# Cross-attention and a top-1 mixture of experts on one core: which rounds carry the shared FFN's chunks, and where GELU's table is loaded

## Chip, cores, metric

One core of one Trainium2 chip. The metric is the device time of one execution in microseconds (us), the median of several runs. The page and the rows come from one execution recorded by the hardware profiler.

## What is computed

`x` is 64 x 128 x 128 (64 batches of 128 tokens of width 128), the context is 64 x 77 x 128. In short:

```python
x = x + xattn(ctx, ctx, layernorm(x))       # one head: softmax(q k^T / sqrt(128)) v, then Wo
h = layernorm(x)
shared = (gelu(h @ w1s) * (h @ w2s)) @ w3s  # 128 -> 512 -> 128, every token
idx = argmax(h @ Wg)                        # one of 8 experts for each token
final = (gelu(h @ W1[idx]) * (h @ W2[idx])) @ W3[idx]
x = x + shared + final
```

## The kernel before

The 64 batches are worked in 16 groups of four. A prologue takes groups 0 and 1 part of the way, then a Python loop runs rounds `i = 2` to `15`, written out in full. Each engine executes its own list in order; semaphores tie the lists together. Nothing is moved by a scheduler: the order is the order of the code, and the two tables `QUOTA` and `HALVES` say how much side work each round gets.

Round `i` does three things at once. It computes the attention scores of group `i`. It finishes attention, residual, second layer norm, expert choice and list positions of group `a = i - 1`. And it works on the shared FFN, cut in chunks: chunk `n` is a quarter of the 512 inner columns of one group of tokens (four chunks per group, three groups short of all by the end of the loop, so 52 chunks). `QUOTA[i]` chunks fall into round `i`. A chunk is `up(n)` on TensorE (three matmuls for the gate, three for the up half, into one pair of banks), `gelu(n)` on ScalarE and `inner(n)` (gate times up) on VectorE. The gate matmuls of chunk n+1 wait for `gelu(n)`, the up matmuls for `inner(n)`. `down(d)` with `d = i - 3` is the FFN's second matmul for a whole group, from round 3 to round 14, in two halves near the round's end.

TensorE's list in a round: first `up`; `attend(a)`; second `up`; `scores(i)`; `values(i)`; third `up`; `rank(a)`; a fourth `up` if there is one; half of `down`; `transpose_n2(a)`, which waits for the normed rows that VectorE writes in `norm2(a)`; `transpose_probs(i)`; the other half of `down`; `finish_count(a)`; `transpose_in(i+1)`; `keys(i+1)`.

ScalarE's list in a round: `evac_keys(i)`, `evac_x(i)` (copies out of PSUM), `gelu` of the first two chunks, `evac_values(i)`, `gelu` of the third, a one-element Exp into the tile `warm` which brings Exp's table in, `exponentials(i)`, `evac_hi(a)`, `evac_probs(i)`, and `gelu` of a fourth chunk if there is one. GELU and Exp lie in different tables; the build puts an ACT_TABLE_LOAD ahead of the first instruction that needs the other one. The copies need no particular table. `attend(i)` of the next round waits for `evac_keys(i+1)`.

GpSimd's list in a round: `to_lists(i-4)` (four scatters of rows to the expert lists), `rstd2(a)` (the reciprocal deviation that `norm2(a)` waits for), the first `split` of the round, `rstd1` and `norm1` of group i+2, `number_rows(a)`, the other splits. The last groups' `to_lists` are moved up (`is_late`). A `split(n)` turns half an expert's fp32 weights (128 x 512) into a high and a low part, a CAST and a subtraction; there are 16, `HALVES[i]` of them in round `i`, of which SyncE loads the source `raw` with `load_half(n)`, after that round's `load_x` and `load_ctx`. In rounds 2 and 3 the first split also waits for `n2_ready`, the end of `norm2(a)`.

After round 15 come tails of the shared FFN, the tables of the routed part, the padding of the lists (SyncE and ScalarE write it once VectorE has given `pads_ready`, which follows `norm2(15)` in its list), and then the routed part, 41 tiles of tokens, which starts when SyncE has read the first rows back.

Names in the rows: L1134 `transpose_n2`, L1105 `scores`, L1125 `attend`, L1151 to L1153 `up`, L1168 `rank` and `finish_count`, L1078 `keys`, L583 `gelu`, L633 the Exp into `warm`, L559 `evac_keys`, L607 `evac_probs`, L770 `norm2`, L761 the last step of `choose` (`oh`, bf16), L809 `inner`, L466 the subtraction of `split`, L471 and L474 `rstd2`, L494 `to_lists`, L325 `load_half`.

Of the kernel before, what the change touches and what calls it, by code (L numbers as in the profile page):

```python
# [12 lines left out]
ACT = mybir.ActivationFunctionType  # L13
# [28 lines left out]
LAST_BANKS = (1, 5, 6, 7)  # L42
NOWHERE = 4 * TOK
SIDE_PADS = 2
QUOTA = (0,) * 2 + (4,) * 10 + (3,) * 4
HALVES = (2,) * 4 + (1,) * 8 + (0,) * 4

Step = namedtuple("Step", "n lap slot")

# [22 lines left out]
def chunks(i):  # L72
    first = sum(QUOTA[:i])
    return range(first, first + QUOTA[i])


def halves(i):
    first = sum(HALVES[:i])
    return range(first, first + HALVES[i])

# [5 lines left out]
def xattn_moe(nc, x, ctx_t, keys_in, values_in, w1s, w2s, w3s, W1, W2, W3, out):  # L86
# [5 lines left out]
    with ExitStack() as stack:  # L92
        def sb(name, shape, dt=F32):
            return stack.enter_context(nc.sbuf_tensor(name, shape, dt))
# [31 lines left out]
        ones_f = sb("ones_f", [P, 1])  # L126
# [20 lines left out]
        with ExitStack() as early:  # L147
            def eb(name, shape, dt=F32):
                return early.enter_context(nc.sbuf_tensor(name, shape, dt))
# [33 lines left out]
            warm = eb("warm", [P, 1])  # L183
# [70 lines left out]
        def laps(g, ring):  # L254
            return g // ring + 1

        def score_bank(g):
            return bank[1] if g == 1 else bank[4]
# [139 lines left out]
        def _(pool):  # L398
# [33 lines left out]
            def norm1(g):  # L432
                pool.wait_ge(T.nb1_ready, g + 1)
                if g >= 2:
                    pool.wait_ge(T.xnT_ps, g - 1)
                for j in range(G):
                    last = nc.gpsimd.tensor_scalar(b4(xn[g % 2][:, :])[:, j, :], res[:, g * G + j, :],
                                                   rs1[g % 2][:, j:j + 1], nb1[g % 2][:, j:j + 1], ALU.mult, ALU.add)
                last.then_inc(T.xn_ready, 1)
# [20 lines left out]
            def split(n):  # L460
                base = n // 2 * 4 * F + n % 2 * 2 * F
                hi = w12[:, base:base + F]
                pool.wait_ge(raw_loaded[n % 2], 16 * laps(n, 2))
                nc.gpsimd.tensor_copy(hi, raw[n % 2][:, :]).then_inc(T.half_hi, 1)
                pool.wait_ge(T.half_hi, n + 1)
                nc.gpsimd.tensor_tensor(w12[:, base + F:base + 2 * F], raw[n % 2][:, :], hi.bitcast(F32), ALU.subtract  # L466
                                        ).then_inc(T.half_split, 1)
# [37 lines left out]
                split(n)  # L505
            rstd1(3)
            norm1(3)
            split(3)
            for i in range(2, NG):
                if i >= 4:  # L510
                    to_lists(i - 4)
# [31 lines left out]
        def _(act):  # L543
# [11 lines left out]
            def evac_keys(g):  # L555
                act.wait_ge(T.kT_ps, g + 1)
                if g >= 1:
                    act.wait_ge(T.scores_ps, g)
                nc.scalar.copy(kT[:, :].rearrange("p (g c) -> p g c", g=G)[:, :, 0:K],  # L559
                               xy[:, 0:G * K].rearrange("p (g c) -> p g c", g=G)).then_inc(T.kT_sb, 1)  # L560

            def evac_x(g):
                act.wait_ge(T.xnT_ps, g + 1)
                if g >= 1:
                    act.wait_ge(T.scores_ps, g)
                nc.scalar.copy(xnT[:, :], bank[0][:, :]).then_inc(T.xnT_sb, 1)

            def evac_values(g):
                act.wait_ge(T.v_ps, g + 1)
                if g >= 1:  # L570
                    act.wait_ge(T.att_ps, g)
                if g == 1:
                    nc.scalar.copy(vb[0:K, 0:2 * VC], bank[2][0:K, 0:2 * VC])
                    nc.scalar.copy(vb[0:K, 2 * VC:], bank[3][0:K, 0:2 * VC]).then_inc(T.v_sb, 1)
                    return
                nc.scalar.copy(vb[0:K, :].rearrange("p (h c) -> p h c", h=2),
                               xy[0:K, :].rearrange("p (h c) -> p h c", h=2)[:, :, 0:2 * VC]).then_inc(T.v_sb, 1)

            def gelu(n):
                act.wait_ge(T.gate_ps, n + 1)  # L580
                if n >= 2:
                    act.wait_ge(T.inner_ready, n - 1)
                nc.scalar.activation(sge[n % 2][:, :], shared_banks(n)[0][:, :], ACT.Gelu).then_inc(T.gelu_done, 1)  # L583

            def exponentials(g):
                act.wait_ge(T.nmax_ready, g + 1)
                act.wait_ge(T.lgx_ready, g + 1)
                if g >= 1:
                    act.wait_ge(T.prT_ps, g)
                    act.wait_ge(T.xy_read, g)  # L590
                for j in range(G):
                    last = nc.scalar.activation(pr[:, j * SC:j * SC + K], score_bank(g)[:, j * KC:j * KC + K],
                                                ACT.Exp, bias=nmx[:, j:j + 1], scale=1.0,
                                                accum_out=pr[:, j * SC + K:j * SC + SC])
                last.then_inc(T.exp_done, 1)

            def evac_hi(g):
                act.wait_ge(T.n2T_ps, g + 1)
                if g >= 2:
                    act.wait_ge(T.up_ps, NK * (g - 1))  # L600
                nc.scalar.copy(shi[g % 2], bank[7]).then_inc(T.hi_ready, 1)

            def evac_probs(g):
                act.wait_ge(T.prT_ps, g + 1)
                if g >= 1:
                    act.wait_ge(T.att_ps, g)
                nc.scalar.copy(prT[0:SC, :], score_bank(g)[0:SC, :]).then_inc(T.prT_sb, 1)  # L607
# [15 lines left out]
            for i in range(2, NG):  # L623
                a = i - 1
                if i > 2:
                    evac_keys(i)
                    evac_x(i)
                for n in chunks(i)[0:2]:
                    gelu(n)
                evac_values(i)  # L630
                for n in chunks(i)[2:3]:
                    gelu(n)
                nc.scalar.activation(warm[:, :], ones_f[:, :], ACT.Exp)  # L633
                exponentials(i)
                evac_hi(a)
                evac_probs(i)
                for n in chunks(i)[3:]:
                    gelu(n)

# [756 lines left out]
```

## Time and profile before

| | us |
|---|---|
| runs | 448.86, 448.61, 452.63 (median 448.86) |
| the profiled execution | 448.0 |
| its span, first to last instruction | 446.2 |
| TensorE busy in it | 420.3 (94%) |
| VectorE, ScalarE, GpSimd busy | 290.8, 263.6, 246.7 |
| mean granted TensorE clock | 0.997 of 2.4 GHz |

A row of the timeline gives the start, the duration, engine, line, operation, output and inputs, a count, and in brackets the idle time of the engine before it with what ended it. Times are from the span's start. The rounds lie between about 26 and 225 us, the routed part after 248 us.

### The profile page before, as it was taken

To read this page: it belongs to the slowest core of one execution; us is meant where nothing else is said; L and a number is where in the kernel's file an instruction comes from. 1 tells how busy PE (TensorE), PEld (TensorE's weight loads), DVE (VectorE), ACT (ScalarE), POOL (GpSimd) and SP (SyncE) were. 2 spreads that over 40 slices of the span, in tenths; PEclk is the share of its full clock that TensorE was granted. 3 is DMA by queue.
4 is the path that set the end of the run, shared out by engine and by line. 5 is a ranking of instruction groups with operands and counts; after the bars stand their busy time and mean duration, and the time that the engine had idled before them with its cause. 6 is when DMAs were issued, how large, how long until landed. Compare 5 with 4: busy or idle time off the path is not lost. (4 is left out here: it accounts for less than half of the span.)

```text
span 446.2 us, 10323 instructions
## 1 busy us (share of the span) xinstructions
PE 420.3 (94%) x3187; PEld 382.7 (86%) x3187; DVE 290.8 (65%) x819; ACT 263.6 (59%) x475; POOL 246.7 (55%) x388
## 2 busy tenths in 40 slices
PE   8887989999999999999789899999999999999993
PEld 7765878888898888888677899999999999999983
DVE  2786676667756776566667566666667666566653
ACT  2546645665657655665634376666666766767720
POOL 6887588677777778667673033433524433434340
PEclk9999999999999999999999999999999999999998
DMA  8132231233213431273125333223223223221006
GB/s 254 54 90 68 85 110 53 63 105 111 67 67 86 109 111 42 81 217 113 65 84 142 114 94 87 82 59 92 74 76 94 61 83 90 66 83 43 12 21 189
DMA packets 36012, 40.14 MB, mean 90 GB/s; under 512 B 4086, under 2 KB 29432, under 8 KB 35968
## 3 DMA queue, kind: packets, MB, share of 16 engines
q1 hardware_dynamic: 28464, 25.51, 21.1%
q0 software_dynamic: 5344, 12.63, 8.0%
q10 hardware_dynamic: 2160, 1.47, 1.1%
q8 instruction: 21, 0.34, 0.3%
q14 instruction: 23, 0.19, 0.1%
HBM read 24.60 MB, written 15.44 MB: 90 GB/s over the span
## 5 line engine op out<-in xcount | busy, mean ns | idle before, releaser
L535 POOL DMA_INDIRECT y<-row_buf,res x61 | 59.2, 970 | 89.7 <-DVE row_buf L924 81.1
L654 ACT CAST w_t<-w 128x1024 fp32r x82 | 85.3, 1044 | 9.1 <-issue 7.1
L494 POOL DMA_INDIRECT token_rows<-stage,pos x64 | 64.2, 1003 | 25.1 <-issue 22.9
L1286 PE MATMUL bank<-xh,w_t 128*128 128x256 f32 x240 | 72.3, 301 | 0.0
L662 ACT ACTIVATE sge<-bank 128x512 f32<-128x512 f32 x71 | 42.4, 597 | 50.6 <-PE bank L1288 48.5
L1288 PE MATMUL bank<-xh,w_t 128*128 128x256 f32 x240 | 67.5, 281 | 0.0
L1287 PE MATMUL bank<-xl,w_t 128*128 128x256 f32 x240 | 67.4, 281 | 0.0
L809 DVE TENSOR_TENSOR sg<-sge,bank 128x512 f32<-128x512 f32 x64 | 43.8, 684 | 33.2 <-PE bank L1153 17.9
L583 ACT ACTIVATE sge<-bank 128x512 f32<-128x512 f32 x64 | 38.4, 600 | 45.2 <-PE bank L1153 36.9
L905 DVE TENSOR_TENSOR sg<-sge,bank 128x512 f32<-128x512 f32 x60 | 41.1, 686 | 34.2 <-ACT sge L662 34.1
L1151 PE MATMUL bank<-parts_s,w 128*128 128x512 f32 x128 | 57.6, 450 | 5.5 <-ACT sge L583 4.3
L1162 PE MATMUL bank<-w,sg 128*128 128x128 f32 x480 | 58.8, 276 | 0.0
L1162 PEld LDWEIGHTS bank<-w,sg 128*128 128x128 f32 x480 | 56.8, 192 | 1.0
L1153 PE MATMUL bank<-parts_s,w 128*128 128x512 f32 x128 | 50.5, 394 | 0.0
L1152 PE MATMUL bank<-parts_s,w 128*128 128x512 f32 x128 | 50.1, 392 | 0.0
L1286 PEld LDWEIGHTS bank<-xh,w_t 128*128 128x128 f32 x240 | 45.3, 189 | 0.7 <-DVE sg L913 0.6
L1287 PEld LDWEIGHTS bank<-xl,w_t 128*128 128x128 f32 x240 | 45.4, 189 | 0.0
L1288 PEld LDWEIGHTS bank<-xh,w_t 128*128 128x128 f32 x240 | 45.2, 188 | 0.0
L1319 PE MATMUL bank<-res,sg 128*128 128x128 f32 x328 | 43.3, 275 | 0.1
L1319 PEld LDWEIGHTS bank<-res,sg 128*128 128x128 f32 x328 | 40.7, 191 | 1.7 <-DVE sg L918 0.5
L1151 PEld LDWEIGHTS bank<-parts_s,w 128*128 128x128 f32 x128 | 24.0, 188 | 18.0 <-issue 7.6
L899 DVE COPY res<-w 128x512 f32 x41 | 18.5, 452 | 22.9 <-issue 17.5
(187 smaller groups left out, 860.7 us busy)
## 6 DMA issues: line engine op xcount, KB each, us to landing
res<-token_rows SPq DMA_DIRECT2D x30, 257.0 KB, 2.8
res<-x SPq DMA_DIRECT2D x16, 256.0 KB, 4.1
raw<-L_ffn_W SPq DMA_DIRECT2D x16, 256.0 KB, 3.8
cxT<-ctx_t SPq DMA_DIRECT2D x16, 154.0 KB, 2.8
res<-token_rows SPq DMA_DIRECT2D x11, 128.5 KB, 2.1
token_rows<-padding SPq DMA_DIRECT2D x8, 128.5 KB
token_rows<-stage,pos POOLq DMA_INDIRECT x64, 3.3
res<-y SPq DMA_DIRECT2D x4, 256.0 KB, 3.5
```

Source lines behind the costliest of these rows:

```text
L494: nc.gpsimd.indirect_dma_start(rows, bass.IndirectOffsetOnAxis(ap=pos[g % 4][:, j:j + 1], axis=0), stage[g % STAGES][:, j * ROW:(j + 1) * ...
L535: nc.gpsimd.indirect_dma_start(out_rows, bass.IndirectOffsetOnAxis(ap=row_in[t.slot][:, j, 2 * D:ROW].bitcast(I32), axis=0), row_out[t.slo ...
L654: nc.scalar.copy(w12_t[t.slot % 2][:, w * 2 * F:(w + 1) * 2 * F], w12[:, bass.ds(e * (4 * F) + w * 2 * F, 2 * F)].bitcast(F32)).then_inc(T ...
L809: nc.vector.tensor_tensor(into[:, k * 512:(k + 1) * 512], sge[n % 2][:, :], shared_banks(n)[1][:, :], ALU.mult).then_inc(T.inner_ready, 1)
L1151: mm(dst, hi, shi[s % 2], start=True, stop=False)
L1152: mm(dst, hi, slo[s % 2], start=False, stop=False)
L1153: mm(dst, lo, shi[s % 2], start=False, stop=True).then_inc(done, 1)
L1162: last = mm(bank[1][:, j * D:(j + 1) * D], sg[g % 2][:, k * 512 + j * P:k * 512 + (j + 1) * P], w3[:, (E * NK + k) * D:(E * NK + k + 1) * ...
L1286: mm(dst, hi, xh[q][:, :], start=True, stop=False)
L1287: mm(dst, hi, xl[q][:, :], start=False, stop=False)
L1288: last = mm(dst, lo, xh[q][:, :], start=False, stop=True)
L1319: last = mm(bank[5 + j][:, 0:D], gg[t.slot % 2][:, k * wide + j * P:k * wide + (j + 1) * P], w3_t[t.slot % 2][:, k * D:(k + 1) * D], start ...
```

## The change

Round 2 gets three chunks where it had four, round 12 four where it had three; the sum stays 52. So rounds 3 to 12 have four chunks and rounds 2 and 13 to 15 three, and the chunks from number 3 to 39 are worked one slot later, those from 40 on where they were. In each round of three chunks a one-element GELU is added behind `evac_probs(i)`. `split(3)`, which stood ahead of round 2 behind `norm1(3)`, becomes round 2's first split, behind `rstd2(1)` and the wait for `n2_ready`; the next ones follow one place later, and round 12 gets one. `load_half` moves along with them on SyncE.

```diff
-QUOTA = (0,) * 2 + (4,) * 10 + (3,) * 4
-HALVES = (2,) * 4 + (1,) * 8 + (0,) * 4
+QUOTA = (0,) * 2 + (3,) + (4,) * 10 + (3,) * 3
+HALVES = (2, 1, 2, 2) + (1,) * 9 + (0,) * 3
...
             rstd1(3)
             norm1(3)
-            split(3)
             for i in range(2, NG):
...
                 exponentials(i)
                 evac_hi(a)
                 evac_probs(i)
+                if not chunks(i)[3:]:
+                    nc.scalar.activation(warm[:, :], ones_f[:, :], ACT.Gelu)
                 for n in chunks(i)[3:]:
                     gelu(n)
```

ScalarE, from the end of round 2 into round 3, before (`parts_s<-xy` is `evac_hi(1)`, `prT<-bank` is `evac_probs(2)`, `sge<-bank` a `gelu`, `kT<-xy` `evac_keys(3)`, `row_buf<-bank` `evac_x(3)`):

```order
L601 CAST parts_s<-xy 128x512 [waits n2T_ps]
L607 COPY prT<-bank 78x512 [waits att_ps,prT_ps]
L583 ACT_TABLE_LOAD [waits inner_ready]
L583 ACTIVATE sge<-bank 128x512 [waits gate_ps]
L559 COPY kT<-xy 128x4x77 [waits scores_ps,kT_ps]
```

And in the changed kernel:

```order
L600 CAST parts_s<-xy 128x512 [waits n2T_ps]
L606 COPY prT<-bank 78x512 [waits att_ps,prT_ps]
L637 ACT_TABLE_LOAD
L637 ACTIVATE warm<-ones_f 128x1
L558 COPY kT<-xy 128x4x77 [waits scores_ps,kT_ps]
```

The table load stays where it was; the chunk's `gelu` behind it has become a one-element one, and chunk 3's real `gelu` now follows the two copies of round 3.

ScalarE, from the end of round 13 into round 14, before (the same names, groups 13 and 14):

```order
L607 COPY prT<-bank 78x512 [waits att_ps,prT_ps]
L559 COPY kT<-xy 128x4x77 [waits scores_ps,kT_ps]
L566 COPY row_buf<-bank 128x512 [waits scores_ps,xnT_ps]
L583 ACT_TABLE_LOAD [waits inner_ready]
L583 ACTIVATE sge<-bank 128x512 [waits gate_ps]
```

And in the changed kernel:

```order
L606 COPY prT<-bank 78x512 [waits att_ps,prT_ps]
L637 ACT_TABLE_LOAD
L637 ACTIVATE warm<-ones_f 128x1
L558 COPY kT<-xy 128x4x77 [waits scores_ps,kT_ps]
L565 COPY row_buf<-bank 128x512 [waits scores_ps,xnT_ps]
```

The load has moved from behind the two copies of the next round to ahead of them.

GpSimd, at the start of round 2, before (`w<-raw` and `w<-raw,w` are a split, `ve_1` and `rs_1<-ve_1,neghalf` are `rstd2(1)`):

```order
L464 CAST w<-raw 128x512 [waits raw_loaded1]
L466 TENSOR_TENSOR w<-raw,w 128x512 [waits half_hi]
L471 TENSOR_SCALAR ve_1<-st_1 128x4 [waits stats2]
L474 TENSOR_TENSOR rs_1<-ve_1,neghalf 128x4 [waits ve2_ready]
L464 CAST w<-raw 128x512 [waits raw_loaded0,n2_ready]
```

And in the changed kernel:

```order
L471 TENSOR_SCALAR ve_1<-st_1 128x4 [waits stats2]
L474 TENSOR_TENSOR rs_1<-ve_1,neghalf 128x4 [waits ve2_ready]
L464 CAST w<-raw 128x512 [waits raw_loaded1,n2_ready]
L466 TENSOR_TENSOR w<-raw,w 128x512 [waits half_hi]
```

One split has gone from ahead of `rstd2(1)`, and the first split behind it is now number 3.

## Rows read from the trace of the kernel before

**Rows 1.** Waits of TensorE: us in total, times, longest.
```profile
PE xy L1134 <- DVE stage L770: 5.6, 6, 2.3
PE bank L1151 <- ACT sge L583: 4.3, 5, 1.6
```

**Rows 2.** Timeline, TensorE, end of round 2 and start of round 3.
```profile
32.62 0.40 PE L1153 MATMUL bank<-parts_s,w 128*128 128x512 f32 x1
33.78 0.19 PE L1168 MATMUL bank<-oh,tri 128*128 128x32 bf16 x1 [0.76 <-DVE oh L761]
36.55 0.66 PE L1134 MATMUL xy<-identwg,stage 128*128 128x128 f32 x4 [0.55 <-DVE stage L770]
...
40.36 0.47 PE L1151 MATMUL bank<-parts_s,w 128*128 128x512 f32 x1 [1.62 <-ACT sge L583]
...
44.15 1.02 PE L1105 MATMUL bank<-kT,row_buf 128*128 128x85 f32 x8
```

**Rows 3.** Timeline, ScalarE, end of round 2.
```profile
34.27 0.20 ACT L633 ACTIVATE warm<-ones_f 128x1 f32<-128x1 f32 x1
...
38.33 1.28 ACT L583 ACT_TABLE_LOAD   x1
39.62 0.60 ACT L583 ACTIVATE sge<-bank 128x512 f32<-128x512 f32 x1
```

**Rows 4.** Timeline, VectorE: round 2, then one row of round 3.
```profile
32.61 1.11 DVE L761 TENSOR_TENSOR oh<-is_best,win 128x32 bf16<-128x32 f32 x1
...
34.32 0.66 DVE L809 TENSOR_TENSOR sg<-sge,bank 128x512 f32<-128x512 f32 x1
...
35.39 1.10 DVE L770 TENSOR_SCALAR stage<-res,st,rs 128x128 f32<-128x128 f32 x4
...
46.99 0.19 DVE L761 TENSOR_TENSOR oh<-is_best,win 128x32 bf16<-128x32 f32 x1
```

**Rows 5.** Timeline, GpSimd, round 2: the subtraction of split 3.
```profile
32.40 1.27 POOL L466 TENSOR_TENSOR w<-raw,w 128x512 fp32r<-128x512 f32 x1
```

**Rows 6.** Timeline, TensorE, round 12 and start of round 13.
```profile
174.82 1.02 PE L1105 MATMUL bank<-kT,row_buf 128*128 128x85 f32 x8
...
180.52 0.66 PE L1134 MATMUL xy<-identwg,stage 128*128 128x128 f32 x4 [0.38 <-DVE stage L770]
...
187.49 0.47 PE L1151 MATMUL bank<-parts_s,w 128*128 128x512 f32 x1 [0.68 <-ACT sge L583]
...
188.96 1.02 PE L1105 MATMUL bank<-kT,row_buf 128*128 128x85 f32 x8
```

**Rows 7.** Timeline, ScalarE, start of round 13.
```profile
184.53 0.42 ACT L559 COPY kT<-xy 128x308 f32<-128x308 f32 x1 [2.26 <-PE xy L1078]
...
185.46 1.28 ACT L583 ACT_TABLE_LOAD   x1
```

**Rows 8.** Timeline, GpSimd: `rstd2` of groups 14 and 15.
```profile
218.84 0.20 POOL L471 TENSOR_SCALAR ve<-st 128x4 f32<-128x4 f32 x1 [0.69 <-DVE st L742]
...
231.64 0.24 POOL L471 TENSOR_SCALAR ve<-st 128x4 f32<-128x4 f32 x1
```

**Rows 9.** Timeline, TensorE: the routed part's first transpose.
```profile
248.68 0.41 PE L1272 MATMUL xy<-identwg,res 128*128 128x128 f32 x2 [1.35 <-DMA res<-token_rows]
```

**Rows 10.** Timeline, SyncE's queue, round 2: weight halves 4 and 5.
```profile
32.04 1.99 SPq L325 DMA_DIRECT2D raw<-L_ffn_W  x2
```

**Rows 11.** The page's DMA issues: count, KB each, us from issue to landing.
```profile
raw<-L_ffn_W SPq DMA_DIRECT2D x16, 256.0 KB, 3.8
```

**Rows 12.** Timeline, TensorE: the scores of rounds 11 and 15.
```profile
160.53 1.02 PE L1105 MATMUL bank<-kT,row_buf 128*128 128x85 f32 x8
...
217.26 1.02 PE L1105 MATMUL bank<-kT,row_buf 128*128 128x85 f32 x8
```

**Rows 13.** Timeline, VectorE, round 4: `norm2(3)`.
```profile
64.58 2.49 DVE L770 TENSOR_SCALAR stage<-res,st,rs 128x128 f32<-128x128 f32 x4 [1.34 <-POOL rs L474]
```

**Rows 14.** Stretches: width, PE, PEld, DVE, ACT, POOL busy, granted clock, DMA.
```profile
218.00:226.00 8.00, 5.74 (x44) 4.93 (x44) 5.52 (x20) 6.27 (x15) 6.06 (x9) 1.00 0.21 75
```

## The prediction

> **What bounds the kernel now.** First the page: TensorE is busy for 94% of the span, so a change pays only where TensorE waits, or where a stretch is bound by another engine. Then TensorE's waits [rows 1]: the two longest sums are 5.6 us for the rows of `norm2` and 4.3 us for a `gelu`. Then the timeline at the two places that the diff touches.
>
> *Round 2.* The third `up` ends at 33.02; `rank` waits 0.76 for `oh`, `transpose_n2` starts at 36.55 after 0.55 of waiting, and the first `up` of round 3 waits 1.62 for chunk 3's `gelu`; round 3's scores start at 44.15 [rows 2]. That `gelu` is late because the table load runs 38.33 to 39.61 between `evac_probs` and it [rows 3]. `oh` takes 1.11 where the same instruction takes 0.19 one round later [rows 4], and it ends at 33.72 with GpSimd's subtraction of split 3, 32.40 to 33.67 [rows 5]: the split holds it.
>
> *Rounds 12 to 15.* With three chunks, the round's end has no `gelu` that would bring the table in, so the load comes behind the next round's copies, 185.46 [rows 7], and the second `up` of round 13 waits 0.68 for that `gelu` although TensorE is through with `attend` [rows 6].
>
> *What starts the routed part.* The chain of waits runs through GpSimd here: `rstd2(14)` waits 0.69 for VectorE, then two groups of scatters follow, then `rstd2(15)` at 231.64 [rows 8], `norm2(15)`, the padding and the read of the first rows; TensorE stands 1.35 before 248.68 [rows 9]. A gain in the rounds counts only if this chain comes forward too.
>
> **The change, part by part.** I call T the start of `transpose_n2` in a round and give everything as earlier or later than before.
>
> *Split 3 leaves the place ahead of `rstd2(1)`.* `oh` costs 0.19 again. VectorE then comes to `inner(2)` before the third `up` has ended at 33.02, so this sets its start: about 33.06. From `inner(2)` to `norm2(1)` it is 1.07 (34.32 to 35.39 [rows 4]), so `norm2(1)` starts at 34.14 and not at 35.39, and ends at 35.24. T of round 2 becomes about 35.30, 1.25 earlier, and by then the fourth `up` is gone from ahead of it, so TensorE stands still from 33.1 to 35.3. The split itself now waits for `n2_ready` and for its data. Its load goes out behind the context of round 2, in the place where number 4 went, 32.04 [rows 10], and lands some 3.8 later [rows 11], 35.9. GpSimd then does split 3, `rstd1(4)`, `norm1(4)` and split 4 until 43.8, and `rstd2(2)` until 45.1 (from split 3's start the list takes 9.2, an estimate from the same instructions). `norm2(2)` wants it some 4.5 after the scores of round 3 (T is 5.70 behind the scores [rows 6] and `norm2` starts 1.16 ahead of T [rows 2, 4]), 46.0 by the time below. So 0.9 of slack is left: cost nothing. Beyond it each us of a late load would go to T of round 3.
>
> *Round 2 with three chunks and the one-element GELU.* From T it is 1.78 to the load [rows 2, 3]. Load 1.28; the one-element GELU is not in the trace, and its nearest kin, the one-element Exp, takes 0.20 [rows 3], so it costs between nothing and 0.2 and I take 0.1; then the two copies and the real `gelu`: 0.93 from the first copy to what comes behind the second [rows 7], less about 0.15 since a `gelu` overlaps its predecessor's end where a load does not, plus 0.60. That ends at T + 4.6 = 39.9, and the second `up` of round 3 starts 0.14 later, 40.0. `attend(2)` needs `evac_keys(3)`, done at T + 3.6 = 38.9, where TensorE arrives at 38.7: 0.2 of waiting, swallowed by the longer one. Scores come 1.47 after the second `up` (187.49 to 188.96 [rows 6]): 41.5, where they were at 44.15, 2.65 earlier. I take off 0.2, because `inner(3)` now stands directly ahead of `residual(2)` and makes VectorE late by this much for the fourth `up`. **Gain 2.45**, with one chunk (about 1.45 of TensorE) still to be paid for.
>
> *Rounds 3 to 11* keep their shape with the chunk numbers moved by one; each dependence (`down`, the two `sg` buffers, `evac_hi`) is met by the first chunk of a round where it was met by the last of the round before. **0**.
>
> *Round 12 with four chunks.* A four-chunk round takes 14.29 from scores to scores (160.53 [rows 12] to 174.82); round 12 with three takes 14.14 (174.82 to 188.96 [rows 6]). **Loss 0.15**: the chunk goes almost entirely into what TensorE waited. Its split is hidden as in the rounds before it.
>
> *Rounds 13 and 14 with the table loaded early.* Round 12 of before is a three-chunk round that begins with GELU's table in place: T at 5.70 after its scores [rows 6]. Behind T, load and one-element instruction end at T + 3.2; `evac_keys` cannot start before T + 4.01, because it stands 2.26 waiting for TensorE's `keys` [rows 7]. So the load vanishes in that wait. `gelu` then ends at T + 5.4, the modelled end of `attend` is T + 6.3 (187.49 less the wait of 0.68), and since matmuls that don't wait start before the modelled end of the one in front, I take T + 6.05 for the second `up` and T + 7.5 for the scores. A round is then 13.2. The two from 188.96 [rows 6] to 217.26 [rows 12] took 28.30, and will take 26.4: **gain 1.9** (by the modelled end it would be 1.4).
>
> *Round 15.* No copies stood ahead of the next `gelu`, so its load was early already; the one-element instruction only adds **0.1**. GpSimd's chain comes forward too: `rstd2(14)` gains the 0.69 it waited [rows 8] on top of the 3.25 that T of round 14 has gained. That is 3.9, much the same as on TensorE's side, where the sum is 2.45 - 0.15 + 1.9 - 0.1 = 4.1. I take **4.0** for the start of the routed part, which itself is untouched.
>
> The profiled execution would go from 448.0 to 444.0 (span 446.2 to 442.2). The median of the runs lies 0.9 above the profiled one, so I forecast **444.9**.
>
> A price that a page disputes: the row gives a table load 1.28 and the `gelu` behind it starts 0.01 later [rows 3]. The Trainium skill, ScalarE: Activation LUTs, section What ACT_TABLE_LOAD costs, counts 1.28 for the load plus 1.38 for a drain, 2.66 for every switch. By it the load in round 2 would end 1.4 later and the gain would shrink to about 2.6. The row decides, but the one-element form behind this load is not in the trace, hence a small chance for it below.
>
> **The rivals.**
> - *The gain stops at GpSimd.* If GpSimd sets the pace of rounds 13 to 15, `rstd2(15)` comes forward by what round 2 gave less round 12, 2.3, and a little of the wait: 2.6 in all, 446.3. For it: from one `rstd2` to the next, with two groups of scatters between, it is 12.8 [rows 8], and I want rounds of 13.2. Against it: `rstd2(14)` waited for VectorE, not the reverse. Chance 0.2, with the page's drain case (446.3) in it.
> - *A collision ends.* `norm2(3)` took 2.49 instead of 1.1, after 1.34 of waiting for GpSimd [rows 13], since a split ran into it. If GpSimd comes to round 4 a little earlier or later against VectorE, up to 1.4 more is gained: 443.5. For it: GpSimd's list of rounds 2 and 3 is what I move. Against: GpSimd and the loads move by nearly the same amount. Chance 0.2.
> - *The clock falls, slower.* TensorE now stands for 2.2 us in round 2, shortly after the stretch of small filler matmuls. If the granted clock went to its lower level, every us of work there costs another; from 4 us of TensorE work at 1.2 GHz on the gain is gone, and a whole round (14 us) would give 455. Against it: the longest wait now is 2.3 [rows 1], and its stretch shows the clock at 1.00 [rows 14]. Chance 0.04.
> - *The diff does nothing to the time*, because the routed part's start hangs on loads or scatters that don't move: 448.9. Nothing on the chain has a fixed time. Chance 0.04.
>
> My forecast (444.9, its own range 444.0 to 445.8) has 0.52.
>
> **How the numbers follow.** The range takes in the collision's end and the GpSimd rival with its low bound (2.0 of gain left): 443.2 to 447.0. About 1% (4.5 us) is what a measurement of this kernel can tell from no change, and my forecast lies just short of it: faster by over 1% needs under 444.4. That is the collision rival and a third of the forecast's own range, 0.37; slower 0.04; the rest within 1%, 0.59.
>
> **What would show it.** After: `oh` of round 2 at 0.2 us; T of round 2 at 35.3; a load on ScalarE at 37.1 and scores of round 3 at 41.5 to 41.7; 14.3 from scores 12 to 13, 13.2 for each of the next two; no wait for a `gelu` in rounds 13 to 15; `rstd2(15)` at 227.6; the first routed transpose at 244.7. I am wrong if T of round 3 waits for `rstd2(2)`, if a load takes over 2 us, or if the routed start moves by less than the scores of round 15 (4.1).

## The result

| | before | after |
|---|---|---|
| runs, side by side | 450.83 (20 runs, 448.61 to 454.51) | 447.54 (20 runs, 442.88 to 451.21) |
| the profiled execution | 448.0 | 445.48 |
| its span | 446.2 | 443.7 |
| mean granted TensorE clock in it | 0.997 | 0.988 |

The ratio of the times is 0.9914, with a 95% interval of 0.9888 to 0.9939: the changed kernel is 0.9% faster, 3.9 us. It leaves out the four runs of the changed kernel that lie more than 1.5% above its fastest (before has none so far up); with all 20 runs of each the medians of the table give 0.9927, 3.3 us. The prediction, 444.9 against 448.86, was a ratio of 0.9912. In absolute numbers the median of all 20 lies 0.5 above the range, that of the 16 (446.76) just inside it: the kernel before itself runs 2.0 us above its first three runs when it is timed 20 times. The profiles differ by only 2.5.

The page of after: header, TensorE's row, and the granted clock in 40 slices. Slices 20 and 23 show an 8, more on which below; the last slice shows one before the change too.

```profile
span 443.7 us, 10327 instructions
...
PE 421.6 (95%) x3187; PEld 385.2 (87%) x3187; DVE 289.0 (65%) x819; ACT 264.1 (60%) x479; POOL 247.2 (56%) x388
...
PEclk9999999999999999999899899999999999999998
```

TensorE's waits, after (us in total, times, longest):

```profile
PE xy L1135 <- DVE stage L771: 6.7, 5, 2.4
PE xy L1273 <- DMA res<-token_rows: 2.1, 1, 2.1
...
PE bank L1152 <- ACT sge L582: 0.3, 1, 0.3
```

Against [rows 1], 4.0 us of waiting for `gelu` are gone and 1.1 more stand ahead of `transpose_n2` (L1135). TensorE's timeline, after, round 2 and the start of round 3, then the scores of rounds 5 and 6, which answer to [rows 2]:

```profile
32.86 0.19 PE L1169 MATMUL bank<-oh,tri 128*128 128x32 bf16 x1
35.38 0.65 PE L1135 MATMUL xy<-identwg,stage 128*128 128x128 f32 x4 [2.26 <-DVE stage L771]
39.21 1.17 PE L1126 MATMUL xy<-vb,prT 78*128 78x136 f32 x8 [0.26 <-ACT kT L558]
41.61 1.02 PE L1106 MATMUL bank<-kT,row_buf 128*128 128x85 f32 x8
...
70.79 1.02 PE L1106 MATMUL bank<-kT,row_buf 128*128 128x85 f32 x8
85.41 1.02 PE L1106 MATMUL bank<-kT,row_buf 128*128 128x85 f32 x8
```

ScalarE, after, the same place, which answers to [rows 3]:

```profile
37.15 1.28 ACT L637 ACT_TABLE_LOAD   x1
38.44 0.20 ACT L637 ACTIVATE warm<-ones_f 128x1 f32<-128x1 f32 x1
38.55 0.40 ACT L558 COPY kT<-xy 128x308 f32<-128x308 f32 x1
39.33 0.61 ACT L582 ACTIVATE sge<-bank 128x512 f32<-128x512 f32 x1
```

VectorE, after, round 2, and `norm2(3)` in round 4, which answer to [rows 4] and [rows 13]:

```profile
32.28 0.19 DVE L762 TENSOR_TENSOR oh<-is_best,win 128x32 bf16<-128x32 f32 x1
33.12 0.69 DVE L810 TENSOR_TENSOR sg<-sge,bank 128x512 f32<-128x512 f32 x1
34.22 1.10 DVE L771 TENSOR_SCALAR stage<-res,st,rs 128x128 f32<-128x128 f32 x4
...
62.07 1.11 DVE L771 TENSOR_SCALAR stage<-res,st,rs 128x128 f32<-128x128 f32 x4 [1.38 <-POOL rs L474]
```

TensorE, after, from round 12 to the routed part, which answers to [rows 6], [rows 9] and [rows 12]:

```profile
170.95 1.02 PE L1106 MATMUL bank<-kT,row_buf 128*128 128x85 f32 x8
...
185.22 1.02 PE L1106 MATMUL bank<-kT,row_buf 128*128 128x85 f32 x8
...
191.64 0.65 PE L1135 MATMUL xy<-identwg,stage 128*128 128x128 f32 x4 [1.11 <-DVE stage L771]
...
199.15 1.02 PE L1106 MATMUL bank<-kT,row_buf 128*128 128x85 f32 x8
...
212.59 1.02 PE L1106 MATMUL bank<-kT,row_buf 128*128 128x85 f32 x8
...
218.46 1.11 PE L1135 MATMUL xy<-identwg,stage 128*128 128x128 f32 x4 [2.45 <-DVE stage L771]
...
245.11 0.41 PE L1273 MATMUL xy<-identwg,res 128*128 128x128 f32 x2 [2.14 <-DMA res<-token_rows]
```

GpSimd, after: split 3, round 13's first scatter and `rstd2(12)`, `rstd2(15)`, which answer to [rows 8]:

```profile
35.38 0.61 POOL L464 CAST w<-raw 128x512 fp32r<-128x512 f32 x1 [2.01 <-DVE stage L771]
...
184.11 1.09 POOL L494 DMA_INDIRECT token_rows<-stage,pos  x1 [0.16 <-issue]
...
189.38 1.05 POOL L474 TENSOR_TENSOR rs<-ve,neghalf 128x4 f32<-128x4 f32 x1
...
227.30 0.22 POOL L471 TENSOR_SCALAR ve<-st 128x4 f32<-128x4 f32 x1
```

**Where the time went in the profiles.** I cut each profile at the scores of rounds 2 and 15, the first routed transpose and the last matmul. `a1_after` is a second profile of the changed kernel, taken with the experiments; the mean clock here is that of the profiled execution.

| us | to scores 2 | scores 2 to 15 | to routed start | routed part | end | span | clock |
|---|---|---|---|---|---|---|---|
| before | 29.69 | 187.57 | 31.42 | 190.11 | 7.41 | 446.2 | 0.997 |
| after | 29.69 | 182.90 | 32.52 | 191.72 | 6.87 | 443.7 | 0.988 |
| after, again (a1) | 30.01 | 184.07 | 32.81 | 190.12 | 7.19 | 444.2 | 0.996 |

The rounds give 4.67 in the first profile of after. From scores to scores that is 2.54 in round 2, 1.40 in round 4 (16.10 before, 14.70 after), -0.30 in round 5 (14.32, then 85.41 - 70.79 = 14.62), -0.13 in round 12, 0.29 and 0.64 in rounds 13 and 14, and 0.23 in all the others. Then 1.1 are lost between round 15 and the routed part and 1.6 within the routed part. The second profile has round 4 at 16.06 again and the routed part at 190.12. So these two, 1.40 and 1.61, come and go from one execution to the next and can't be put down to the change.

### The profile page after: what moved, and what is told of

The parts are those of the page before. It is cut to its first block and busy times, and to the rows that moved or that the text cites. A ratio compares the mean times of both kernels' runs of the same rounds, so it can differ in the third digit from the quotient of the medians.

```text
span 443.7 us, 10327 instructions
## 1 busy us (share of the span) xinstructions
PE 421.6 (95%) x3187; PEld 385.2 (87%) x3187; DVE 289.0 (65%) x819; ACT 264.1 (60%) x479; POOL 247.2 (56%) x388
## 3 DMA queue, kind: packets, MB, share of 16 engines
q10 hardware_dynamic: 2160, 1.47, 1.1%
## 5 line engine op out<-in xcount | busy, mean ns | idle before, releaser
L1163 PE MATMUL bank<-w,sg 128*128 128x128 f32 x480 | 60.1, 280 | 0.0
L1163 PEld LDWEIGHTS bank<-w,sg 128*128 128x128 f32 x480 | 58.2, 195 | 1.1
```

What stands on the lines that cost most here:

```text
L1163: last = mm(bank[1][:, j * D:(j + 1) * D], sg[g % 2][:, k * 512 + j * P:k * 512 + (j + 1) * P], w3[:, (E * NK + k) * D:(E * NK + k + 1) * ...
```

## The experiments

Each kernel is the changed one but for the edit shown, and computes all of the reference. Three parts can be taken back apart: the table `QUOTA`; the table `HALVES` with `split(3)`; and the one-element GELU. Ratios are against the kernel before, run beside each, with the 95% interval. The runs were made in three groups, each on one chip: first the four kernels right below; then the changed kernel again, no split, the filler and the pads first; last no chunks and the other three with filler. Before has a median of 449.12, 451.14 and 450.99 in them, so between groups only ratios can be compared.

### Each part alone

**The split alone** (`e1_split_only`), and **the split with the chunks** (`e4_no_gelu`):

```diff
-QUOTA = (0,) * 2 + (3,) + (4,) * 10 + (3,) * 3
+QUOTA = (0,) * 2 + (4,) * 10 + (3,) * 4
                 evac_probs(i)
-                if not chunks(i)[3:]:
-                    nc.scalar.activation(warm[:, :], ones_f[:, :], ACT.Gelu)
```

`e1_split_only` has both pieces of this diff, `e4_no_gelu` only the second.

> Only the move of split 3 (with the list of splits and loads that goes with it); four chunks in round 2 and three in round 12 as before, no one-element GELU. Theory A (the gain adds up from places: oh and norm2(1) in round 2, the chunk moved to round 12, the early table load in rounds 13 and 14): oh of round 2 takes 0.2 us, transpose_n2 of round 2 starts at 35.3 to 35.4, the scores of round 3 at about 42.9 (1.2 earlier than before's 44.15). In rounds 12 and 13 split 15 makes GpSimd's scatters start later, so up to 0.7 is given back there. Total 0.5 to 1.2 us faster, or 1.9 to 2.6 if the stretched norm2(3) of round 4 (2.49 us before, 1.11 after) also goes with the split. Theory B (the split is only a bystander, the gain of rounds 2 and 3 is the chunk's): transpose_n2 stays at 36.5 because the fourth chunk stands ahead of it, total 0.

> The changed kernel without the one-element GELU (split 3 moved and QUOTA changed). Theory A: round 2 as in the changed kernel up to transpose_n2 (35.4), then the load stands behind the copies, scores of round 3 at about 42.0 (changed kernel 41.6); rounds 13 and 14 at 14.1 to 14.3 instead of 13.9 and 13.4. The scores of round 15 come about 1.2 to 1.5 us later than in the changed kernel (212.59). Total 2 to 3 us faster than before. Rival (the one-element GELU gives nothing because GpSimd binds rounds 13 to 15): less than 0.6 us later.

**The one-element GELU alone** (`e2_gelu_only`), and **the chunks alone** (`e3_quota_only`): in both, the split goes back.

```diff
-HALVES = (2, 1, 2, 2) + (1,) * 9 + (0,) * 3
+HALVES = (2,) * 4 + (1,) * 8 + (0,) * 4
...
             norm1(3)
+            split(3)
             for i in range(2, NG):
```

`e2_gelu_only` has the old `QUOTA` besides, `e3_quota_only` lacks the one-element GELU.

> Only the one-element GELU in the rounds of three chunks, which here are 12 to 15; split 3 and QUOTA as before. Theory A: the waits for a gelu at the start of rounds 13, 14 and 15 (0.68, 0.59, 0.59 before) vanish and each of the three rounds gets 0.6 to 1.0 shorter from scores to scores (14.14, 14.22, 14.08 before); total 1.8 to 2.7 us faster at the scores of round 15, and a little less at the end. Rival (GpSimd's scatters set the pace there): the time goes into transpose_n2's wait for norm2, and less than 1 us arrives at rstd2(15).

> Only QUOTA: three chunks in round 2, four in round 12; split 3 where it was, no one-element GELU. Theory A: transpose_n2 of round 2 stays near 36.5 (norm2(1) is held by oh and the split, not by the chunk), the table load now stands behind the two copies of round 3, scores of round 3 at about 43.2, 1.0 earlier; round 12 costs 0.15 more. Total 0.5 to 1.0 us faster. Theory B (the chunk alone carries rounds 2 and 3): scores of round 3 at 41.6, total 2.3 us faster.

Measured:

| | median | ratio | scores 2 to 15 | round 2 | rounds 12, 13, 14 |
|---|---|---|---|---|---|
| before | | | 187.57 | 14.46 | 14.14, 14.22, 14.08 |
| split alone | 448.09 | 0.9972 (0.9950 to 0.9995) | 186.53 | 13.28 | 14.12, 14.22, 14.08 |
| GELU alone | 445.31 | 0.9921 (0.9896 to 0.9945) | 184.75 | 14.48 | 13.20, 13.19, 13.19 |
| chunks alone | 448.91 | 1.0000 (0.9979 to 1.0021) | 187.66 | 14.56 | 14.27, 14.09, 14.08 |
| split and chunks | 448.05 | 0.9984 (0.9958 to 1.0011) | 187.89 | 13.78 | 14.25, 14.10, 14.07 |

TensorE, GELU alone: the scores of rounds 12 and 15, three rounds apart.

```profile
176.60 1.02 PE L1107 MATMUL bank<-kT,row_buf 128*128 128x85 f32 x8
...
216.18 1.02 PE L1107 MATMUL bank<-kT,row_buf 128*128 128x85 f32 x8
```

Three rounds in 39.58, 13.2 each: the prediction's price for such a round, 13.2, is right, and an instruction that takes 0.1 of ScalarE (38.44 to 38.55 above) brings nearly the whole gain of the change. The two kernels with the new `QUOTA` stayed below what I had expected of them: 0.5 to 1.0 us for the chunks alone, where the ratio leaves nothing, and 2 to 3 us for split and chunks, where it leaves 0.7.

The split alone, TensorE in round 2: scores and T.

```profile
31.01 1.02 PE L1104 MATMUL bank<-kT,row_buf 128*128 128x85 f32 x8
...
36.70 0.66 PE L1133 MATMUL xy<-identwg,stage 128*128 128x128 f32 x4 [0.55 <-DVE stage L769]
```

T comes 5.69 after the scores, where before has 36.55 - 29.69 = 6.86 [rows 2]: 1.17 earlier (the scores of round 2 stand at 29.69 in before, from the table above). `oh` of round 2 takes 0.19 in this and the eight other profiles in which split 3 has moved, and 1.11 in the five in which it has not: what held it was the split. The chunks alone, TensorE at the same places, and then a stretch behind T (columns as in [rows 14]):

```profile
30.15 1.02 PE L1105 MATMUL bank<-kT,row_buf 128*128 128x85 f32 x8
...
36.90 0.66 PE L1134 MATMUL xy<-identwg,stage 128*128 128x128 f32 x4 [2.51 <-DVE stage L770]
...
44.71 1.02 PE L1105 MATMUL bank<-kT,row_buf 128*128 128x85 f32 x8
```

```profile
36.00:42.00 6.00, 5.10 (x25) 4.30 (x26) 2.25 (x9) 4.11 (x13) 4.66 (x10) 0.72 0.17 52
```

T stays where it was (6.75 after the scores), and the missing chunk has become 2.51 of waiting. What there was to gain behind T, where no `gelu` of a fourth chunk is waited for, is gone with the clock: 0.72 in the stretch, and 7.81 from T to the next scores where before has 7.60. The same befell split and chunks together (clock 0.66 from 36 to 41 us): 13.78, where the sum of the two should have been under 13.3. That profile also has a round 7 of 15.21 instead of 14.3, because `norm2(6)` took 2.49 there beside a split, as `norm2(3)` does in round 4.

### The changed kernel once more, and without one part

**As it is** (`a1_after`), **without the split** (`e5_no_split`, the second diff above), and **without the chunks** (`e9_no_quota`, the line `QUOTA` of the first).

> The changed kernel once more, beside the three below on one chip. Theory A: 3 to 4.5 us faster than before in the runs; its profile shows the same starts of the rounds up to the scores of round 15 (212.6 within 0.5), and where a wait of TensorE of 2.1 us or more stands (rounds 2 and 15, the start of the routed part), the granted clock may or may not fall behind it.

> The changed kernel with split 3 back at its old place and the old list of splits, so that round 12 has none. Theory A: transpose_n2 of round 2 at 36.5, scores of round 3 at about 42.8 (1.2 later than the changed kernel's 41.6), but transpose_n2 of round 13 waits less than the changed kernel's 1.11 for norm2, because the scatters of round 13 start earlier, and round 13 takes 13.2 to 13.4 instead of 13.9. Total 0.5 us behind the changed kernel, or 1.9 if norm2(3) is stretched again. Rival (the wait in round 13 has nothing to do with split 15): round 13 keeps 13.9.

> The changed kernel with QUOTA as before: split 3 moved and the one-element GELU in rounds 12 to 15, four chunks in round 2 and three in round 12. Theory A (places add up): scores of round 2 to scores of round 3 take 13.3 us (as with the split alone), rounds 13 to 15 start 13.2 to 13.6 after one another, scores of round 2 to scores of round 15 take 183.7 to 184.3 (before 187.57, the changed kernel 182.90 and 184.07 in two profiles). So QUOTA alone is worth nothing within 0.3, and the time is the changed kernel's or, since no wait of 2.3 us is left in round 2, up to 1 us better. Rival (QUOTA carries a part of the gain): 1 us or more behind the changed kernel.

| | median | ratio | mean clock of the runs | scores 2 to 15 | round 2 | rounds 12, 13, 14 |
|---|---|---|---|---|---|---|
| a1 | 446.06 | 0.9904 (0.9873 to 0.9934) | 0.993 | 184.07 | 11.94 | 14.83, 13.19, 13.43 |
| no split | 450.12 | 0.9973 (0.9944 to 1.0003) | 0.982 | 186.30 | 15.11 | 14.26, 13.20, 13.21 |
| no chunks | 446.95 | 0.9914 (0.9881 to 0.9946) | 0.996 | 185.45 | 13.29 | 13.20, 14.35, 13.19 |

Two things follow. First, without the chunks the kernel is as fast as with them, within the intervals (its profile even holds one more stretched `norm2`, in a round 7 of 15.25). Second, leaving the split out seems to cost 0.7% (3 us, where I had expected 0.5), more than twice what the split gives alone; the clock of that kernel is the lowest of all.

The rounds 12 to 14 hold a miss of mine. Every kernel in which the GELU is early and round 12 has *no* split has its three-chunk rounds at 13.2. With the split in round 12, round 13 takes 13.93 (after), 14.35 (no chunks), but 13.19 in a1. GpSimd and VectorE in the kernel without the chunks, then in the one without the split, at the same place (first scatter of round 13, `rstd2(12)`, `norm2(12)`):

```profile
188.01 1.09 POOL L494 DMA_INDIRECT token_rows<-stage,pos  x1 [0.17 <-issue]
...
193.29 1.05 POOL L474 TENSOR_TENSOR rs<-ve,neghalf 128x4 f32<-128x4 f32 x1
...
194.38 1.11 DVE L771 TENSOR_SCALAR stage<-res,st,rs 128x128 f32<-128x128 f32 x4 [1.06 <-POOL rs L474]
```

```profile
186.74 1.09 POOL L494 DMA_INDIRECT token_rows<-stage,pos  x1 [2.14 <-issue]
...
192.02 1.05 POOL L474 TENSOR_TENSOR rs<-ve,neghalf 128x4 f32<-128x4 f32 x1
...
194.35 1.11 DVE L772 TENSOR_SCALAR stage<-res,st,rs 128x128 f32<-128x128 f32 x4
```

Without a split in round 12 GpSimd stands 2.14 ahead of the scatters and `norm2(12)` waits for nothing. With it GpSimd comes straight from the split (0.17), and `norm2(12)` waits 1.06 for `rstd2(12)`. In the profile of after the same wait is 0.65, and TensorE's ahead of `transpose_n2` 1.11, as shown above.

How late the scatters are hangs on one more thing, the landing of the split's weight half. The six profiles with an early GELU and a split in round 12 (the kernels with filler and with the pads first come below):

| us | from the load's issue to the split's start | first scatter ahead of the scores of round 13 | rounds 12, 13 |
|---|---|---|---|
| pads first | 4.79 | 1.02 | 14.26, 14.03 |
| after | 4.70 | 1.11 | 14.27, 13.93 |
| a1 | 4.19 | 2.22 | 14.83, 13.19 |
| filler | 3.73 | 2.10 | 14.25, 13.19 |
| no chunks | 4.08 | 0.70 | 13.20, 14.35 |
| no chunks, filler | 3.95 | 0.91 | 13.27, 14.16 |

Behind a four-chunk round 12, a half that lands early enough hides the split entirely; behind a three-chunk one it is late in both profiles. The 14.83 of a1 comes from the round before, whose split the kernel before has too: GpSimd waited for a load issued at 160.70, and `norm2(11)` then waited 1.15 for `rstd2(11)` and took 1.47.

```profile
165.94 0.61 POOL L464 CAST w<-raw 128x512 fp32r<-128x512 f32 x1 [2.54 <-DMA raw<-L_ffn_W]
```

### The clock

**A filler in TensorE's waits** (`e6_filler`), the same **without the split** (`e10_no_split_filler`), **without the GELU** (`e12_no_gelu_filler`), and **without the chunks** (`e11_no_quota_filler`, where the first piece says only `i == NG - 1`):

```diff
+                if i in (2, NG - 1):
+                    keep_busy(28, bank[1])
                 transpose_n2(a)
...
+            keep_busy(24, bank[0])
             fetch_T(tile(0, 0))
```

`keep_busy` issues small matmuls whose result nobody reads; they stand where TensorE waits anyway.

> The changed kernel with small filler matmuls (28 of 128x128 bf16, about 1.8 us) into an idle bank ahead of transpose_n2 in rounds 2 and 15, and 24 ahead of the first transpose of the routed part: they lie in TensorE's waits. Theory C (the profiled changed kernel lost about 1 us because the granted clock fell behind the 2.1 us wait at the start of the routed part, 245 to 249 us): granted clock 1.00 in 244 to 252, the routed part from its first transpose to the end takes 197.5 us as before instead of 198.6, runs 0.5 to 1.5 us below the changed kernel's and less scattered. Rival (the fall of the clock has no part in the time): same as the changed kernel within 0.3.

> The kernel e5 (changed kernel without the move of split 3) with the filler matmuls of e6 in the waits of rounds 2 and 15 and ahead of the routed part. Theory C (e5 was 3 us behind the changed kernel because its waits of 2.4 to 2.6 us let the clock fall, which in its runs showed a mean granted clock of 0.982 against 0.993): mean granted clock of the runs at 0.994 or above, no stretch at the lower level in the profile before the end, scores of round 2 to round 3 in 13.4 to 13.6 us instead of 15.11, time 1.5 to 3 us below e5. Rival (the move of the split does it in another way): no more than 0.5 us below e5.

> The kernel e4 (changed kernel without the one-element GELU) with the fillers of e6. Theory C and A together: the clock does not fall in round 2, scores of round 2 to round 3 in 12.4 to 12.8 instead of e4's 13.78; mean granted clock 0.994 or above instead of 0.989; 0.5 to 1.5 us below e4; and still 1.5 to 2.5 us behind the changed kernel, which is what the one-element GELU gives in rounds 13 and 14 and at the start of round 3. Rival: no change against e4.

> The kernel e9 with the filler matmuls of round 15 and of the routed part's start, none in round 2, where no long wait is left. Theory C: no fall of the clock before the end, 0 to 1 us below e9 and the changed kernel, the best of this study. Rival: as e9.

| | without filler | with filler |
|---|---|---|
| changed kernel | 0.9904 (0.9873 to 0.9934), clock 0.993 | 0.9908 (0.9880 to 0.9937), 0.994 |
| no split | 0.9973 (0.9944 to 1.0003), 0.982 | 0.9911 (0.9876 to 0.9945), 0.995 |
| no GELU | 0.9984 (0.9958 to 1.0011), 0.989 | 0.9945 (0.9918 to 0.9972), 0.992 |
| no chunks | 0.9914 (0.9881 to 0.9946), 0.996 | 0.9953 (0.9926 to 0.9980), 0.993 |

The stretches behind the three long waits (width, PE, PEld, DVE, ACT and POOL busy, granted clock, DMA), first without the split, then without the split and with the filler (there the first and the third):

```profile
34.00:42.00 8.00, 5.42 (x26) 4.53 (x27) 4.19 (x15) 5.58 (x16) 5.94 (x12) 0.58 0.31 95
...
222.00:226.00 4.00, 3.89 (x19) 3.31 (x20) 1.18 (x6) 3.31 (x7) 2.62 (x4) 0.63 0.27 99
...
250.00:254.00 4.00, 4.00 (x23) 4.00 (x23) 2.96 (x12) 0.00 (x0) 0.00 (x0) 0.57 0.07 21
```

```profile
34.00:42.00 8.00, 6.81 (x66) 5.85 (x67) 4.75 (x16) 5.88 (x17) 5.99 (x12) 1.00 0.32 91
...
244.00:250.00 6.00, 5.70 (x60) 5.25 (x59) 3.42 (x12) 2.58 (x3) 0.00 (x0) 1.00 0.39 132
```

Near 0.5 is the lower level, 1.2 GHz. The same reading of the changed kernel's first profile, behind the waits of 2.45 and 2.14:

```profile
218.00:222.00 4.00, 3.54 (x16) 3.08 (x17) 1.53 (x6) 2.72 (x7) 2.97 (x5) 0.57 0.28 99
...
244.00:250.00 6.00, 4.89 (x29) 4.92 (x30) 3.11 (x12) 1.08 (x2) 0.00 (x0) 0.72 0.36 116
```

Over the ten profiles without filler there are 20 places where TensorE stood still for 2.1 to 2.7 us, in round 2, round 15 or ahead of the routed part. Behind 11 of them the clock fell, behind 9 it did not, and the length of the wait doesn't tell which (2.45 with a fall in after, 2.45 without in a1). With the filler in the wait there are 11 places and no fall. Three profiles have a fall ahead of round 2 besides (GELU alone from 8 to 15 us, pads first from 8 to 11, split and chunks from 26 to 29). A fall at the routed start costs 1.6: the three profiles with one have 191.7 there, all others 190.06 to 190.34. In round 2 it costs 1.0 (the pads-first kernel below has 12.91 where a1 has 11.94) to 2.1 (no split, 15.11 against 13.03 with the filler).

So most of what leaving the split out seemed to cost was the clock: with the filler that kernel is level with the changed one (its two intervals, without and with filler, 0.9944 to 1.0003 and 0.9876 to 0.9945, only just touch, and come from two chips). In the kernel without the GELU round 2 goes from 13.78 to 12.35 with the filler: 2.11 less than before, of which the split alone gave 1.18. The chunks alone at full clock were not measured. Between the kernels with filler the split is worth nothing that can be measured: 184.34 from scores 2 to 15 without it, 183.73 with it. It gives 1.1 in round 2 (13.03 without it, 11.92 with it), and over the six profiles of the table above rounds 12 to 14 are 0.2 to 1.2 longer than without a split in round 12. The filler brings the changed kernel itself nothing, where I had expected 0.5 to 1.5 us. Without the chunks, which I had expected to be the best of all, it seems to hurt (the intervals of the two overlap). That kernel's end, behind the last matmul, took 8.2; the four profiles with filler have 7.4 to 8.8 there and the others 6.8 to 7.9. I can't say why, and the kernel without the split, which loses nothing by the filler, has 8.2 too.

### The padding ahead of the last norm

**VectorE's last list changed** (`e7_pads_first`):

```diff
             positions(end)
-            norm2(end)
...
             dve.sem_inc(T.pads_ready, 1)
+            norm2(end)
```

> The changed kernel with norm2(15) behind pads_ready in VectorE's list. Theory D (the routed part starts when the list padding has landed, and the padding waits for norm2(15) and so for GpSimd's last scatters): SyncE's padding goes out 0.7 to 1.0 us earlier (233.3 to 236.7 in the changed kernel), the first routed transpose starts 0.7 to 1.0 earlier than 245.1, and the time falls by as much. Rival (the scatters of the last group or their landing release the first read): norm2(15) is 0.4 later, so the time rises by 0.4.

Median 447.50, ratio 0.9909 (0.9876 to 0.9942), like the changed kernel: the expected gain of 0.7 to 1.0 us did not show in the runs. From T of round 15 to the first routed transpose it is 25.92 where a1 has 26.94, but over all the profiles this stretch is 25.4 to 27.1, so one profile does not show that the edit shortened it. The chain of waits shows what takes over, first in the changed kernel, then here (start, us, what):

```profile
236.68 5.36 DMA token_rows<-padding
242.21 2.76 DMA res<-token_rows
```

```profile
237.27 6.40 DMA token_rows<-stage,pos
243.91 2.83 DMA res<-token_rows
```

With the padding earlier, the last scatters end the wait, at 243.7. To bring the padding forward alone moves the end of the wait only as far as the scatters allow.

## Why the prediction came out as it did

**Round 2: right to 0.1.** `oh` 0.19 as said. `inner(2)` 33.12 (33.06), `norm2(1)` 34.22 (34.14), T 35.38 (35.3), the load 37.15 (37.1), the wait at `attend` 0.26 (0.2), scores 41.61 (41.5). GpSimd began split 3 at 35.38, released by `norm2(1)` and not by its data, which I had at 35.9, and `rstd2(2)` never became a wait. The one-element GELU held ScalarE for 0.11. What made these steps come out is that each was followed along one engine's list with durations of the same instruction, and not guessed as a share.

**The table load: the row was right.** Its successor starts 0.01 after the 1.28 are over (37.15 + 1.28 = 38.43, 38.44) here as in [rows 3]. The Trainium skill, ScalarE: Activation LUTs, section What ACT_TABLE_LOAD costs, has another 1.38 for a drain; no profile of this case shows it, with a one-element GELU behind the load either.

**Round 4: a rival that chance decides.** In the first profile `norm2(3)` took 1.11 and not 2.49, because the split's CAST came at 63.10, when `norm2(3)` (62.07 to 63.18) was all but through. That looks like the rival "a collision ends". In a1 and all but one of the other profiles of changed kernels round 4 takes 16.0 to 16.2 as before (the pads-first kernel: 15.04). One profile would have confirmed it; the second took it back. What decides is again the landing of a weight half: GpSimd waited for it in the first profile, 4.67 after its issue at 58.43, and found it there in a1, 3.56 after its issue.

```profile
63.10 0.62 POOL L464 CAST w<-raw 128x512 fp32r<-128x512 f32 x1 [1.06 <-DMA raw<-L_ffn_W]
```

**Round 5: not foreseen.** The step "Rounds 3 to 11: 0" is off by little. In all nine profiles with the new `QUOTA` the round takes 14.6, in all five with the old one 14.3. In the first profile rounds 6 to 11 are 0.03 to 0.06 shorter each, 0.23 in sum, which gives most of it back. In the same nine profiles, and in none of the other five, VectorE stands for 0.33 ahead of the `inner` of round 5's third chunk, and `norm2(4)` and T come by as much later:

```profile
74.59 0.69 DVE L810 TENSOR_TENSOR sg<-sge,bank 128x512 f32<-128x512 f32 x1 [0.33 <-issue]
```

The profile shows nothing that ended this wait, so its cause is open.

**Round 12: the time right, its consequence missed.** 14.27 (14.29). But "its split is hidden as in the rounds before it" is the step that failed: it is hidden from TensorE in round 12 and can make GpSimd's scatters, `rstd2(12)` and `norm2(12)` of round 13 late, as it does in four of the six profiles with an early GELU (13.93 to 14.35 for 13.2). I had costed the moved work where it stands and not asked what is queued behind it on GpSimd. With rounds 13 and 14 at their old length it would have been right (14.07 to 14.22 in the three profiles with the split and without the GELU), but the round behind it had just been made 0.9 shorter.

**Rounds 13 and 14: 0.93 for 1.9.** The size of the early load was right (13.2 a round, three times in the GELU-alone kernel). Of the 1.0 that is missing, 0.7 is the split's, in round 13, and 0.25 is in round 14, where `norm2(13)` took 1.36 and not 1.11. That second piece stands in a1 and in the filler kernel too, where round 13 loses nothing, and its cause is open. In a1 the first piece is absent, but round 12 takes 0.54 too much, by a late load in round 11.

**From round 15 to the routed part: a sign of being wrong that came.** The scores of round 15 moved by 4.67, `rstd2(15)` by 4.3 (227.30, where I had 227.6), the issue of the last padding by 4.17 (236.68 for 240.85), and the routed start by 3.57, where I had 4.0. It moved by less than the scores, which I had named as a sign of being wrong: I had allowed 0.1 for the way between, and it took 1.1, in a1 1.4. Half of this is the landing of the last padding, 5.36 where it took 4.81; over the profiles it takes 4.5 to 6.2. "The routed part's start hangs on scatters" was among my rivals, for all of the gain; a part of the gain does get lost on this way.

**The routed part: "itself untouched" failed in one profile.** The clock fell behind the wait of 2.14 and it took 1.6 longer. I had the mechanism as a rival at 0.04, but with the fall in round 2 only, and with a cost of 4 us or more as the case that decides. In these profiles it falls in each of the three places at times, for 1 to 2 us each in round 2 and at the routed start. This makes the kernel's time scatter and does not turn the sign.

**The sum: right with errors that cancel.** 4.1 was wanted at the scores of round 15. Without round 4's chance gift the first profile gives 4.67 - 1.40 = 3.3, and a1 3.5. The runs say 3.9 (with an interval from 2.8 to 5.0), or 3.3 with none left out. The GELU-alone kernel, at 0.9921, leaves 0.1 to 0.2 of a per cent for the rest of the change (0.9914 and 0.9904 with all of it), less than the intervals can tell from nothing, while the sum credited round 2 with 2.45 of the 4.0. That share of round 2 is in the profile of a1 (14.46 to 11.94) and is lost again: the chunk is paid in round 12 (14.27, where the GELU alone has 13.20), up to 1.2 in rounds 12 to 14, and 0.3 in round 5. Each of the two gains that the sum names, in round 2 and by the early load, is there; that the losses it left out and the gains it left out bring the total to within 0.1% of the forecast is luck.

**The absolute level.** I took the median of before as its profiled execution plus 0.9. That execution had a granted clock of 0.997, and the later executions of before have a mean of 0.988 to 0.992. Over the 29, 17 and 29 executions of before beside the three groups, each 0.01 less of mean clock goes with 1.5, 1.0 and 2.3 us more (correlation -0.66, -0.40 and -0.72). So falls of the clock go with a part of the spread. They don't explain the level: the first two groups differ by 0.002 in mean clock and by 2.0 us in the median. Three runs were a small sample, and why the later ones lie higher is open; no execution of before with a low clock was profiled.

## What to carry to other kernels

Where two function tables alternate on ScalarE, look at each load's place in the list: one element of the next function, put ahead of the work that waits anyway, moved the load out of the path for 0.1 us and gave 0.95 for each round (42.44 for three rounds before, 39.58 with it). Before work is moved into a cover, follow the engine's list into the next round, above all when the same change shortens it. And take a second profile before a difference of 1 us in one place is put down to the change: two of the largest differences here, 1.4 in round 4 and 1.6 in the routed part, did not come again in the second one.

## What the runs showed of the hardware

Without filler, a wait of TensorE of 2.1 to 2.7 us was followed by a fall of the granted clock to the lower level in 11 of 20 places and by none in 9, with the same kernel on both sides (a wait of 2.45 in both profiles of the changed one). A fall in round 2 or at the routed start cost 1.0 to 2.1 us in what followed. 24 to 28 small matmuls in the wait kept the clock at 1.00 in 11 of 11. The Trainium skill, TensorE: Matmul & The Clock Gate, section HAM oscillation, says that idle gaps of the engine bring the lower clock back; that is seen here. It gives its rule for longer gaps; here waits of 2.14 to 2.63 us were enough in 11 places of 20.

The landing of one padding write, from issue to the release of the read behind it, took 4.5 to 6.2 us over the profiles (5.36 and 5.47 in the two of the changed kernel), a spread of 1.7 where the whole change gained 3.9. A 256 KB weight half took 3.1 to 5.2 us from its issue to the start of the split that waited for it, in the rounds from 4 on with one such load. What sets either was not tried.

Some VectorE instructions are stretched beside a GpSimd one: `oh` took 1.11 beside the subtraction of split 3 and 0.19 without it, and `norm2(3)` 2.47 to 2.62 where a split's CAST ran into it, and 1.11 where the CAST came as it ended.
